# A decoder layer with four expert attentions: first score job of an expert ahead of the last value product of the one before

## The chip, the cores and the metric

The kernel runs on 8 cores of one Trainium2 chip, a batch element per core, with no traffic between the cores. The metric is the device time of the slowest core in microseconds.

## What is computed

A pre-norm decoder layer for 224 tokens of width 512: self-attention with two sets of keys and values, cross-attention on 750 context tokens, and a layer of four experts, each an attention of its own. The change lies in the experts:

```python
for e in range(e_total):                         # 4 experts
    member = (top2 == e).any(-1)                 # router's two best
    q, k, v = xg @ wq[e] + bq[e], xg @ wk[e] + bk[e], xg @ wv[e] + bv[e]
    att = jnp.einsum('bqhd,bkhd->bhqk', q, k) * 0.5          # 16 heads of 32
    att = jnp.where(validg[:, None, None, :], att, -1e9)
    att = jax.nn.softmax(att, axis=-1)
    y = jnp.einsum('bhqk,bkhd->bqhd', att, v) @ wo[e] + bo[e]
    out = out.at[bidx, order].add(wg[..., None] * y)
```

## The kernel before

Each engine has its own list of work, written out by hand, and the lists meet only in semaphores. Before the experts come the two attentions and the router. From there on (`experts`, L1145) TensorE goes through the experts e = 0 to 3, and each expert has these steps:

- Score jobs `scores(e, j)`, j = 0 to 3 (L1469 to L1491): queries against keys for 8 of the 16 heads (a pair of head groups m = 2·pair, 2·pair + 1) and one half of the tokens. They write `st`, all four score banks of PSUM, so there is one job at a time: the next waits until VectorE has read the maxima (`score_read`). The very first, j = 0, waits instead for the last exponential of the expert before (`exp_done`), which read the same banks.
- `maxima(e, j)` on VectorE (L1372): a reduction of a score job, written as negative maxima. `turn(e, pair)` (L1493) transposes them into `pv[0]`, and `max_rows` (L1380) copies them out as rows.
- `score_tile(e, i)`, i = 0 to 3 (L1505): the scores once more, keys by queries, less the maxima. ScalarE takes their exponentials (`exps`, L1278, instruction L1284).
- `value_tile(e, i)` (L1527, matmuls L1545): exponentials times values and times ones, for the two head groups of the pair i // 2. Group m writes bank `pv[m % 2]`. i = 0 and 1 fill groups 0 and 1, i = 2 and 3 fill groups 2 and 3. Before a bank is written anew, the divide that read it must be done (`o_ready`).
- `divide(e, m)` on VectorE (L1409 to L1419): four chained instructions per head group, a reciprocal of the sums, the product, and its split into two halves in `o_split`.
- `do("e.out0")` and `do("e.out1")` (L138 by way of `pe_output`): the output product of expert e, from `o_split`, for each half of the tokens. It waits for all four divides of that expert. `add_output` (L1400) on VectorE adds it to the result.

Work of the neighbouring experts is laid beside the score jobs by the table `beside` (L1166): behind scores(e,0) come the query jobs q0 and q1 of expert e+1 for e = 1 and 2, and behind scores(e,2) the output product `out0` of expert e-1. Expert 3 has no next one. Its table is `[[], ["2.out0"], ["2.out1"], []]`: nothing behind scores(3,0), and `2.out0` directly behind scores(3,1), ahead of scores(3,2) and of the transposition of the maxima.

At a boundary between two experts TensorE's list reads: value_tile(e-1,2), value_tile(e-1,3), scores(e,0), the jobs beside it, scores(e,1). VectorE's list reads: divide(e-1,0), divide(e-1,1), values(e,1), divide(e-1,2), divide(e-1,3), maxima(e,0), maxima(e,1), max_rows(e,0).

The waits of the transposition, the first reader of what the divides leave, and of the output product:

```python
def turn(e, pair):
    pe.wait_ge(score_read, turns * e + QT * (pair + 1))
    ...
    elif e:
        pe.wait_ge(o_ready, M * e - 1)      # divide(e - 1, 2) done
...
    elif what == "out":
        pe.wait_ge(o_ready, M * (e + 1))    # divide(e, 3) done
```

Of the kernel before, what the change touches and what calls it, by code (L numbers as in the profile page):

```python
# [24 lines left out]
M = KC  # L25
# [42 lines left out]
def wait_read(eng, ring, job):  # L68

    eng.wait_ge(ring.freed(job), ring.at[job] // NA + 1)  # L70
# [1074 lines left out]
def experts(nc, c, weights, bq_in, bk_in, bv_in, bo_in, out):  # L1145
# [4 lines left out]
    with ExitStack() as ctx:  # L1150
# [6 lines left out]
        last = E - 1  # L1157
        pairs = M // 2
        turns = QT * pairs
# [67 lines left out]
        def rows_of(r):  # L1227
            return slice(HD * r, HD * (r + 1))

        with nc.Block() as block:  # L1230
# [97 lines left out]
            def _(dve):  # L1328
# [43 lines left out]
                def maxima(e, j):  # L1372

                    pair, q = divmod(j, QT)
                    dve.wait_ge(score_ready, turns * e + j + 1)
                    dve.tensor_reduce(neg_max[:, q, :, 2 * pair:2 * pair + 2],  # L1376
                                      c.st_all[0:T, :, 0:2 * L].rearrange("p r (a n) -> p r a n", a=2),
                                      AX.X, ALU.max, negate=True).then_inc(score_read, 1)

                def max_rows(e, pair):  # L1380

                    dve.wait_ge(max_turned, pairs * e + pair + 1)
                    dve.tensor_copy(max_row[:, pair, :], c.pv[0][:, 0:L]).then_inc(max_copied, 1)

                def values(e, q):

                    job = f"{e}.v{q}"
                    wait_done(dve, ring, job)
                    dve.tensor_tensor(v[:, e % 2, q, :], ring.bank(job)[0:T, :], bv[:, e, :], ALU.add
                                      ).then_inc(ring.freed(job), 1)  # L1390

                def add_output_bias(e):

                    for q in range(QT):
                        if e:
                            wait_read(dve, ring, f"{e - 1}.out{q}")
                        dve.scalar_tensor_tensor(out=c.x_sb[:, q, :], in0=bo[:, e, :], scalar=gate[:, e, q:q + 1],
                                                 in1=c.x_sb[:, q, :], op0=ALU.mult, op1=ALU.add).then_inc(bo_added, 1)

                def add_output(e, q):  # L1400

                    job = f"{e}.out{q}"
                    dve.wait_ge(bo_added, QT * e + (q + 1))
                    wait_done(dve, ring, job)
                    dve.scalar_tensor_tensor(out=c.x_sb[:, q, :], in0=ring.bank(job)[0:T, :],
                                             scalar=gate[:, e, q:q + 1], in1=c.x_sb[:, q, :],
                                             op0=ALU.mult, op1=ALU.add).then_inc(ring.freed(job), 1)

                def divide(e, m):  # L1409

                    bank = c.pv[m % NPV]
                    high, low = o_split[:, 0, m, :], o_split[:, 1, m, :]
                    pair, a = divmod(m, 2)
                    dve.wait_ge(p_used, 2 * (turns * e + QT * (pair + 1) - 1) + a + 1)
                    chain.link(dve.reciprocal(recip[:], bank[:, L:2 * L]))  # L1415

                    chain.link(dve.tensor_tensor(bank[:, 0:L], recip[:], bank[:, 0:L], ALU.mult))  # L1417
                    chain.link(dve.tensor_copy(high, bank[:, 0:L]))  # L1418
                    o_chain.link(dve.tensor_tensor(low, bank[:, 0:L], high.bitcast(F32), ALU.subtract))  # L1419
# [2 lines left out]
                values(0, 1)  # L1422
                for e in range(E):
                    maxima(e, 0)
                    maxima(e, 1)
                    max_rows(e, 0)
                    if e == last:
                        add_output(e - 1, 0)
                    maxima(e, 2)
                    if 0 < e < last:  # L1430
                        add_output(e - 1, 0)
                    maxima(e, 3)
                    if e:
                        add_output(e - 1, 1)
                    max_rows(e, 1)
                    add_output_bias(e)
                    if e < last:
                        values(e + 1, 0)
                    divide(e, 0)
                    divide(e, 1)  # L1440
                    if e < last:
                        values(e + 1, 1)
                    divide(e, 2)
                    divide(e, 3)
                for q in range(QT):
                    add_output(last, q)

# [1 line left out]
            def _(pe):  # L1449
# [19 lines left out]
                def scores(e, j):  # L1469

                    pair, q = divmod(j, QT)
                    n = turns * e + j
                    if j == 0:
                        pe.wait_ge(gate_ready, 1)
                        pe.wait_ge(qk_ready, len(early) * (e + 1))
                        for job in early[1::2]:
                            wait_read(pe, ring, f"{e}.{job}")
                        if e:
                            pe.wait_ge(exp_done, n)
                    else:  # L1480
                        pe.wait_ge(score_read, n)
                    for a in range(2):
                        m = 2 * pair + a
                        for r in range(R):
                            pe.matmul(c.st_all[0:T, r, a * L:(a + 1) * L],  # L1485
                                      qk["q"][rows_of(r), e % 2, m, q * T:(q + 1) * T],
                                      qk["k"][rows_of(r), e % 2, m, :], start=True, stop=False)
                        for r in range(R):
                            mm = pe.matmul(c.st_all[0:T, r, a * L:(a + 1) * L], picks[rows_of(r), 0, :],  # L1489
                                           mask_row[rows_of(r), e, :], start=False, stop=True)  # L1490
                    mm.then_inc(score_ready, 1)  # L1491
# [35 lines left out]
                def value_tile(e, i):  # L1527

                    pair, t = divmod(i, QT)
                    n = turns * e + i  # L1530
                    if i == 0:
                        pe.wait_ge(max_copied, pairs * (e + 1))
                        for q in range(QT):
                            wait_read(pe, ring, f"{e}.v{q}")
                    pe.wait_ge(exp_done, n + 1)
                    for a in range(2):
                        m = 2 * pair + a
                        g = M * e + m
                        if t == 0 and g >= NPV:
                            pe.wait_ge(o_ready, g - NPV + 1)  # L1540
                        for sums in range(2):
                            for r in range(R):
                                head = R * m + r
                                left = c.ones[0:T, :] if sums else v[:, e % 2, t, head * HD:(head + 1) * HD]
                                mm = pe.matmul(c.pv[m % NPV][rows_of(r), sums * L:(sums + 1) * L], left,  # L1545
                                               p_sb[0:T, n % slots, r, a, :], start=(t == 0 and not sums),
                                               stop=(t == QT - 1), skip_group_check=True)
                        mm.then_inc(p_used, 1)
# [21 lines left out]
                for e in range(E):  # L1570
                    for j in range(turns):
                        scores(e, j)
                        if j == QT:
                            turn(e, 0)
                        for job in beside[e][j]:
                            do(job)
                    score_tile(e, 0)
                    turn(e, 1)
                    if e < last:
                        do(f"{e + 1}.v0")  # L1580
                    for i in range(1, turns):
                        score_tile(e, i)
                        if i == turns - 1 and e < last:
                            do(f"{e + 1}.v1")
                        value_tile(e, i - 1)
                    value_tile(e, turns - 1)
                for q in range(QT):
                    do(f"{last}.out{q}")

# [91 lines left out]
```

## Time and profile before

| | us |
|---|---|
| runs shown | 426.42, 440.2, 423.33 |
| median | 426.42 |
| profiled execution | 423.47 |
| its span, slowest core (5) | 421.7 |
| its span, fastest core (4) | 412.1 |
| experts on core 5, first score job to the end | 248.1 to 421.7 |

| engine, core 5 | busy us | share of the span |
|---|---|---|
| TensorE, matmuls | 369.6 | 88% |
| VectorE | 225.6 | 54% |
| ScalarE | 144.3 | 34% |
| GpSimd | 128.1 | 30% |

A share is a mean over the whole kernel. For this change the timeline says more: it lists the instructions of an engine in order of time, with the idle time ahead of each and what ended it. Windows give the busy time of every engine and TensorE's granted clock in a stretch, where 1.00 is 2.4 GHz and 0.50 is 1.2 GHz. In the rows, PE is TensorE, PEld its weight loads, DVE VectorE, ACT ScalarE and POOL GpSimd. A row merges neighbouring instructions of one kind, and "x8" is their number. Times are from one profiled execution, on core 5 where no other is named.

### The profile page before, as it was taken

Reading aid. Unit: us, or ns where it says so; the run is one execution under the profiler, and the core shown is the slowest. Engines: PE = TensorE matmul, PEld = TensorE weight load, DVE = VectorE, ACT = ScalarE, POOL = GpSimd, SP = SyncE. Lnnn points to the kernel's source line nnn. Section 1 sums busy time; section 2 is a strip of 40 time slices with the busy share of each in tenths; the row PEclk is TensorE's granted clock in tenths of the full one; section 3 lists DMA queues with packets and bytes.
Section 4 is the critical chain, followed back from the end, with each engine's and each line's share of the span. In section 5 each row is a group of like instructions: output and inputs, shape, how many; then the busy total and the mean of one; then the engine's idle time right before and its main releaser. Section 6 shows DMA issues by size and latency. Waiting matters only on the chain. (4 is left out here: it accounts for less than half of the span.)

```text
span 421.7 us, 7406 instructions; the slowest of 8 cores (412.1 to 421.7 us)
## 1 busy us (share of the span) xinstructions
PE 369.6 (88%) x3206; PEld 262.9 (62%) x3206; DVE 225.6 (54%) x344; ACT 144.3 (34%) x160; POOL 128.1 (30%) x74
## 2 busy tenths in 40 slices
PE   1799999999989898889876999999999999496756
PEld 1797766666438455555525989768867886264424
DVE  4563469167653495462366235286558654844451
ACT  1633200435331104334608473643263126003400
POOL 3005015343002003333507889534364004000300
PEclk9999999999999899687995999999999999876858
DMA  7988795000596502024007966524400000000001
GB/s 217 343 291 200 179 286 173 3 2 2 102 213 129 131 2 100 2 101 164 40 0 198 299 238 227 129 88 101 101 2 2 2 2 2 2 0 2 2 0 44
DMA packets 10864, 43.39 MB, mean 103 GB/s; under 512 B 2704, under 2 KB 3184, under 8 KB 7280
## 3 DMA queue, kind: packets, MB, share of 16 engines
q1 hardware_dynamic: 10448, 41.54, 34.6%
q0 software_dynamic: 384, 1.38, 1.5%
q8 instruction: 25, 0.41, 0.4%
q14 instruction: 7, 0.06, 0.0%
HBM read 32.22 MB, written 0.46 MB: 77 GB/s over the span
## 5 line engine op out<-in xcount | busy, mean ns | idle before, releaser
L1253 POOL TENSOR_TENSOR e_w_low<-w,e_w_high 128x2048 fp32r<-128x2048 f32 x16 | 73.5, 4604 | 97.3 <-ACT e_w_high L1264 97.3
L138 PE MATMUL bank<-e_xnt,e_w_high 128*128 128x224 f32 x256 | 46.2, 285 | 0.7 <-POOL e_w_low L1253 0.7
L1284 ACT ACTIVATE e_p<-st,e_mask 112x1792 f32<-112x1792 f32 x16 | 28.1, 1756 | 50.5 <-PE st L1523 50.5
L138 PEld LDWEIGHTS bank<-e_xnt,e_w_high 128*128 128x128 f32 x256 | 40.6, 199 | 2.4 <-issue 2.2
L1376 DVE TENSOR_REDUCE e_neg_max<-st 112x8 f32<-112x1792 f32 x16 | 32.4, 2022 | 16.5 <-PE st L1489 16.4
L1415 DVE RECIPROCAL e_recip<-pv 128x224 f32<-128x224 f32 x16 | 24.9, 1557 | 28.1 <-PE pv L1545 27.8
L924 DVE TENSOR_REDUCE neg_max<-st 112x1 f32<-112x752 f32 x32 | 29.1, 938 | 20.0 <-PE st L1051 20.0
L138 PE MATMUL bank<-e_xnt,e_w_low 128*128 128x224 f32 x128 | 35.9, 281 | 0.0
L1264 ACT CAST e_w_high<-w 128x2048 fp32r<-128x2048 f32 x16 | 30.3, 1899 | 7.4 <-PE bank L138 4.9
L138 PE MATMUL bank<-e_w_high,e_o_split 128*112 128x512 f32 x64 | 23.6, 434 | 4.5 <-issue 4.5
L1051 PE MATMUL st<-x_k_stack,q_stack 96*112 96x376 f32 x64 | 21.4, 431 | 4.7 <-DVE neg_max L924 4.2
L138 PEld LDWEIGHTS bank<-e_xnt,e_w_low 128*128 128x128 f32 x128 | 25.4, 199 | 0.0
L1485 PE MATMUL st<-e_k,e_q 32*112 32x224 f32 x256 | 19.0, 385 | 7.1 <-DVE e_neg_max L1376 7.1
L1519 PE MATMUL st<-e_q,e_k 32*112 32x224 f32 x256 | 20.3, 406 | 4.9 <-ACT e_p L1284 2.7
L705 POOL TENSOR_TENSOR x_k_high<-x_k_raw 125x896 f32<-125x896 f32 x6 | 12.5, 2090 | 37.5 <-ACT x_k_raw L785 37.5
L982 PE MATMUL bank<-w,x_ctx 128*125 128x512 f32 x48 | 23.7, 621 | 0.0
L978 PE MATMUL bank<-x_ctx,w 128*128 128x375 f32 x64 | 23.4, 480 | 0.0
L785 ACT ACTIVATE x_k_raw<-st 125x896 f32<-125x896 f32 x18 | 16.5, 917 | 19.3 <-PE st L1083 19.3
L1545 PE MATMUL pv<-e_p,e_v 112*32 112x224 f32 x256 | 20.3, 393 | 2.7 <-DVE e_o_split L1419 2.7
L138 PE MATMUL bank<-e_w_high,e_xnt 128*112 128x512 f32 x64 | 21.6, 402 | 0.0
L1051 PEld LDWEIGHTS st<-x_k_stack,q_stack 96*112 96x112 f32 x64 | 10.6, 198 | 16.7 <-DVE neg_max L924 12.2
L1545 PE MATMUL pv<-e_p,ones 112*32 112x224 f32 x256 | 20.1, 388 | 0.0
(191 smaller groups left out, 741.4 us busy)
## 6 DMA issues: line engine op xcount, KB each, us to landing
w<-in_e_w_q SPq DMA_DIRECT2D x4, 1024.0 KB, 6.5
w<-in_e_w_k SPq DMA_DIRECT2D x4, 1024.0 KB, 5.7
w<-in_e_w_v SPq DMA_DIRECT2D x4, 1024.0 KB, 5.2
w<-in_e_w_out SPq DMA_DIRECT2D x16, 256.0 KB, 5.6
x_k_stack<-x_k_high SPq DMA_DIRECT2D x8, 375.0 KB, 6.7
x_ctx<-in_ctx_t SPq DMA_DIRECT2D x1, 1500.0 KB, 23.4
x_k_stack<-x_k_raw SPq DMA_DIRECT2D x4, 375.0 KB, 6.5
w<-in_a_w_q SPq DMA_DIRECT2D x1, 1024.0 KB, 8.3
```

The lines of the kernel that those rows point to most:

```text
L138: mm = pe.matmul(o, a, b, start=(i == 0), stop=(i == len(products) - 1))
L924: dve.tensor_reduce(c.neg_max[:, 0, q, M * r + m:M * r + m + 1], c.st[job_slot(i)][0:T, :, 0:CHUNK], AX.XY, ALU.max, negate=True).then_inc ...
L978: mm = pe.matmul(bank[:, 0:HALF], x_w["k"][:, k, m * 128:(m + 1) * 128], ctx_sb[:, k, part], start=(k == 0), stop=last)
L982: mm = pe.matmul(bank[0:CK, :], ctx_sb[:, k, j * CK:(j + 1) * CK], x_w["v"][:, k, :], start=(k == 0), stop=last)
L1051: mm = pe.matmul(c.st[job_slot(k)][0:T, h, 0:CHUNK], q_stack[0:SPLIT_ROWS, r, m, q * T:(q + 1) * T], k_stack[0:SPLIT_ROWS, r, m, h * (C - ...
L1253: pool.tensor_tensor(w_low[:, i], c.w[:, RAW_SLOTS[j % RAWS], :, :], w_high[:, i].bitcast(F32), ALU.subtract).then_inc(w_ready, 1)
L1264: act.copy(w_high[:, i], c.w[:, RAW_SLOTS[j % RAWS], :, :]).then_inc(w_rounded, 1)
L1284: act.activation(p_sb[0:T, n % slots].rearrange("p r a n -> p r (a n)"), c.st_all[0:T, :, 0:2 * L], ACT.Exp, bias=mask[:, e, i % QT:i % QT ...
L1376: dve.tensor_reduce(neg_max[:, q, :, 2 * pair:2 * pair + 2], c.st_all[0:T, :, 0:2 * L].rearrange("p r (a n) -> p r a n", a=2), AX.X, ALU.m ...
L1415: chain.link(dve.reciprocal(recip[:], bank[:, L:2 * L]))
L1519: pe.matmul(c.st_all[0:T, r, a * L:(a + 1) * L], qk["k"][rows_of(r), e % 2, m, t * T:(t + 1) * T], qk["q"][rows_of(r), e % 2, m, :], start ...
L1545: mm = pe.matmul(c.pv[m % NPV][rows_of(r), sums * L:(sums + 1) * L], left, p_sb[0:T, n % slots, r, a, :], start=(t == 0 and not sums), sto ...
```

## The change

On TensorE, scores(e,0) of the experts 1 to 3 is issued ahead of value_tile(e-1,3) instead of behind it. On VectorE, maxima(e,0) is issued ahead of divide(e-1,2), and maxima(e,1) between divide(e-1,2) and divide(e-1,3). The last expert's value tile and divides stay where they were. Waits, buffers and instructions are the same.

```diff
@@ VectorE
                 for e in range(E):
                     maxima(e, 0)
+                    if e:
+                        divide(e - 1, 2)
                     maxima(e, 1)
+                    if e:
+                        divide(e - 1, 3)
                     max_rows(e, 0)
...
                     divide(e, 1)
                     if e < last:
                         values(e + 1, 1)
-                    divide(e, 2)
-                    divide(e, 3)
+                for m in range(2, M):
+                    divide(last, m)
                 for q in range(QT):
                     add_output(last, q)
@@ TensorE
                 for e in range(E):
                     for j in range(turns):
                         scores(e, j)
+                        if j == 0 and e:
+                            value_tile(e - 1, turns - 1)
                         if j == QT:
                             turn(e, 0)
...
                         value_tile(e, i - 1)
-                    value_tile(e, turns - 1)
+                value_tile(last, turns - 1)
                 for q in range(QT):
                     do(f"{last}.out{q}")
```

## Rows read from the trace of the kernel before

**Rows 1.** Head line of the page.

```profile
span 421.7 us, 7406 instructions; the slowest of 8 cores (412.1 to 421.7 us)
```

**Rows 2.** Page, part 1: busy us (share of the span) xinstructions.

```profile
PE 369.6 (88%) x3206; PEld 262.9 (62%) x3206; DVE 225.6 (54%) x344; ACT 144.3 (34%) x160; POOL 128.1 (30%) x74
```

**Rows 3.** Waits of core 5, 248 to 421: us in total, times, longest.

```profile
PE st L1485 <- DVE e_neg_max L1376: 7.1, 4, 6.0
```

**Rows 4.** Windows: length, busy PE, PEld, DVE, ACT, POOL, granted clock, DMA share, GB/s.

```profile
283.50:363.50 80.00, 78.37 (x936) 61.49 (x936) 48.80 (x57) 29.39 (x29) 25.01 (x6) 1.00 0.12 28
363.50:366.50 3.00, 0.05 (x4) 0.00 (x0) 2.86 (x5) 0.00 (x0) 0.00 (x0) 1.00 0.00 0
369.50:373.00 3.50, 3.48 (x27) 2.68 (x28) 1.21 (x1) 0.00 (x0) 0.00 (x0) 0.50 0.00 0
373.50:375.40 1.90, 1.90 (x12) 1.19 (x10) 0.31 (x1) 0.00 (x0) 0.00 (x0) 1.00 0.00 0
394.00:400.50 6.50, 4.34 (x88) 2.61 (x80) 4.84 (x7) 3.51 (x2) 0.00 (x0) 1.00 0.01 3
373.50:418.00 44.50, 33.33 (x321) 21.52 (x319) 19.38 (x26) 8.80 (x5) 4.52 (x1) 0.73 0.02 6
```

**Rows 5.** TensorE's timeline: start us, us, engine line op, [idle before <-releaser].

```profile
369.52 1.10 PE L1485 MATMUL st<-e_k,e_q 32*112 32x224 f32 x8 [5.97 <-DVE e_neg_max L1376]
...
371.68 0.77 PE L138 MATMUL bank<-e_w_high,e_o_split 128*112 128x512 f32 x1
...
375.38 0.65 PE L1485 MATMUL st<-e_k,e_q 32*112 32x224 f32 x8
...
398.44 0.59 PE L1545 MATMUL pv<-e_p,e_v 112*32 112x224 f32 x8 [0.86 <-DVE e_o_split L1419]
```

**Rows 6.** TensorE's timeline, 280 to 284.

```profile
280.55 0.56 PE L1545 MATMUL pv<-e_p,e_v 112*32 112x224 f32 x8
...
282.18 0.65 PE L1485 MATMUL st<-e_k,e_q 32*112 32x224 f32 x8
...
283.34 0.37 PE L138 MATMUL bank<-e_xnt,e_w_high 128*128 128x224 f32 x1
```

**Rows 7.** VectorE's timeline; in brackets idle before and its releaser.

```profile
281.56 1.56 DVE L1415 RECIPROCAL e_recip<-pv 128x224 f32<-128x224 f32 x1 [1.12 <-PE pv L1545]
...
290.66 2.02 DVE L1376 TENSOR_REDUCE e_neg_max<-st 112x8 f32<-112x1792 f32 x1 [1.33 <-PE st L1489]
```

**Rows 8.** TensorE's timeline, 289 to 298.

```profile
289.38 0.65 PE L1485 MATMUL st<-e_k,e_q 32*112 32x224 f32 x8 [0.42 <-DVE e_neg_max L1376]
...
294.75 0.46 PE L138 MATMUL bank<-e_w_high,e_o_split 128*112 128x512 f32 x1
...
297.60 0.38 PE L138 MATMUL bank<-e_xnt,e_w_high 128*128 128x224 f32 x2
```

**Rows 9.** VectorE's timeline, 361 to 374.

```profile
361.70 1.56 DVE L1415 RECIPROCAL e_recip<-pv 128x224 f32<-128x224 f32 x1 [1.13 <-PE pv L1545]
...
367.44 2.02 DVE L1376 TENSOR_REDUCE e_neg_max<-st 112x8 f32<-112x1792 f32 x1
371.79 2.02 DVE L1376 TENSOR_REDUCE e_neg_max<-st 112x8 f32<-112x1792 f32 x1 [2.32 <-PE st L1489]
```

**Rows 10.** ScalarE's timeline: the last exponential of expert 0.

```profile
276.17 1.76 ACT L1284 ACTIVATE e_p<-st,e_mask 112x1792 f32<-112x1792 f32 x1 [1.33 <-PE st L1523]
```

**Rows 11.** TensorE's timeline: output product of expert 1.

```profile
334.83 0.46 PE L138 MATMUL bank<-e_w_high,e_o_split 128*112 128x512 f32 x1
```

**Rows 12.** VectorE's timeline on core 5, 381 to 419.

```profile
381.30 2.02 DVE L1376 TENSOR_REDUCE e_neg_max<-st 112x8 f32<-112x1792 f32 x1 [1.33 <-PE st L1489]
...
418.08 0.75 DVE L1405 SCALAR_TENSOR_TENSOR x_sb<-bank,e_gate,x_sb 112x512 f32<-112x512 f32 x1 [2.00 <-PE bank L138]
```

**Rows 13.** VectorE's timeline on core 0, 383 to 417.

```profile
383.25 2.02 DVE L1376 TENSOR_REDUCE e_neg_max<-st 112x8 f32<-112x1792 f32 x1 [1.33 <-PE st L1489]
...
416.99 0.75 DVE L1405 SCALAR_TENSOR_TENSOR x_sb<-bank,e_gate,x_sb 112x512 f32<-112x512 f32 x1 [1.97 <-PE bank L138]
```

## The prediction

> **What bounds the kernel now.** I began with the head of the page. All eight cores run the same program on a batch element each and span 412.1 to 421.7 us [rows 1]. Everything below is read on core 5, the slowest. The page's summary then says which engine is full: TensorE is busy for 88% of the span and VectorE for 54% [rows 2]. The waits say who holds whom from 248 us on: TensorE's score products waited four times for VectorE's maxima, 7.1 us in all, 6.0 of them in one place [rows 3]. The windows place the rest. From 283.5 to 363.5 us, experts 1 and 2, TensorE is busy for 78.37 of 80 us: there it is the bound. From 363.5 to 369.5 it does nothing while VectorE works on [rows 4, 5]. The granted clock, 1.00 (2.4 GHz) up to 366.5, stands at 0.50 (1.2 GHz) when TensorE starts again, and is at 1.00 once more from 373.5 [rows 4]. So there are two kinds of boundary between experts. At the two middle ones (0 to 1, 1 to 2) two query jobs lie behind the first score job and cover VectorE's divides. At the last one (2 to 3) nothing covers them.
>
> **The change, part by part.** No instruction is added or removed. TensorE issues scores(e,0) before value_tile(e-1,3). VectorE's order at a boundary was divide 2, divide 3, maxima 0, maxima 1, row maxima. It becomes maxima 0, divide 2, maxima 1, divide 3, row maxima. No DMA is moved and SP and GpSimd keep their order. No wait is written anew, but two jobs now stand behind other things. The row maxima (L1383) are queued behind divide 3. And the output product `out0` of the expert before (L138), which needs all four divides (`o_ready >= M*(e+1)`), now needs a divide that is queued behind maxima(e,1).
>
> *Prices.* A score job occupies TensorE for 1.16 us (282.18 to the next product, 283.34), a value tile for about 1.6 (280.55 to 282.18) [rows 6]. From the start of a score job to the start of its maxima it is 1.28 us (289.38 to 290.66), and the maxima take 2.02, 2.05 to the next piece of VectorE [rows 7, 8]. A divide, from the start of one to the next, takes 2.87 us (two from 361.70 to 367.44) [rows 9].
>
> *Middle boundary, 0 to 1.* scores(1,0) takes the slot of the value tile, 280.55. Its sources are there: the last exponential, which reads the same PSUM, ended at 277.93 [rows 10]. The value tile follows at 281.71. The first maxima start at 280.55 + 1.28 = 281.83, since VectorE has been free since 280.44 (281.56 less its idle of 1.12) [rows 7]. They end at 283.88, and divide 2 runs to 286.75. Its sum was ready long before that. The query jobs end where they ended (289.38 less the idle of 0.42, and a step of 0.03 between jobs: 288.99), as the work ahead of them is only swapped. scores(1,1), which waited 0.42 us for the maxima, goes at 288.99 instead of 289.38: a gain of 0.39 [rows 8]. Its maxima run from 290.27 to 292.3, and only then comes divide 3, to 295.2. `out0` went at 294.75 and now waits until 295.23: **+0.48 us** [rows 8]. What is queued behind it on TensorE is a key job and scores(1,3), so the bound engine is later by that much to the end of the expert. The row maxima, which came 0.27 us behind the start of `out0`, end up behind divide 3 as well, 0.2 us later, and their next reader comes a whole key job later. The idle before `out0` (294.4 to 295.2) is 0.8 us; the idle of 0.86 us ahead of 398.44 lies in a stretch that is at 1.00 throughout [rows 4, 5].
>
> *Middle boundary, 1 to 2.* The same by the same steps, 40.08 us later: `out0` goes at 335.3 instead of 334.83, **+0.45** [rows 11].
>
> *Last boundary, 2 to 3* (in the times of before). Divide 2 started 1.01 us behind the start of the value tile at the boundary 0 to 1 (281.56, 280.55), so here the tile started at 361.70 - 1.01 = 360.69, and this is where scores(3,0) goes now [rows 6, 7, 9]. The first maxima start at 360.69 + 1.28 = 361.97 and release TensorE 2.08 us later (367.44 to 369.52), at 364.05. scores(3,1) starts there, 5.47 us earlier than at 369.52, at full clock [rows 5]. But behind it in TensorE's order stands `out0`, and scores(3,2) stands behind `out0`. VectorE does the same four pieces as before without a gap: maxima to 364.02, divide 2 to 366.89, maxima to 368.94, divide 3 to 371.81. Before, divide 3 ended at 367.44; now **4.37 us later** [rows 9]. `out0` went at 371.68 and goes at 371.84, as if nothing had been gained. TensorE has 0.58 us idle, a job of 1.16, and then 6.6 us idle. Behind the idle of 5.97 us the clock stood at 0.50 [rows 4, 5], so I take `out0` to start at half clock. Its twelve products took 2.85 us at full clock (294.75 to 297.60) [rows 8], 0.24 each. A score job took 2.16 us at half clock (369.52 to 371.68) against 1.16, a factor of 1.86, so all twelve at half clock are 5.3 us, 0.44 each. Before, 3.8 us passed from the restart at 369.52 to the rise of the clock between 373.0 and 373.5, and 2.2 of them lay ahead of `out0`, which then took 3.70 us. I take 3.8 us again: 8.6 products at half clock and 3.4 at full are 4.6 us, so scores(3,2) starts at 376.44 instead of 375.38: **+1.1**. The bounds are -0.7 (all at full clock) and +1.8 (all at half).
>
> One rule of the Trainium skill bears on this. The rows show scores(3,2) start at 375.38, when `out0` is through, and not at 373.8, when its own input was ready, the maxima that started at 371.79 [rows 5, 9]. The Trainium skill, PSUM — Partial Sum Buffer, section Engine vs sequencer instructions, says that VectorE's queue is strictly first in, first out and that matmuls start and complete in program order. By that rule, nothing slips past the waiting `out0`, and the sum stands as above. Without it, scores(3,2) could follow the second maxima at 368.96, 6.4 us early. The rows of this trace agree with the rule.
>
> *Sum.* 0.48 + 0.45 + 1.1 = **+2.0 us**, bounds +0.2 and +2.7. Downstream the instructions are the same, but where the clock stands low is not. From the last maxima to the last addition of the output it is 36.8 us on core 5 (381.30 to 418.08) and 33.7 on core 0 (383.25 to 416.99), with the same instructions, because the half-clock stretches lie otherwise [rows 12, 13]. A shift of 2.0 us can move core 5 to the shorter pattern (-3.0) or another core to the longer one (+3.0). I take none in the sum and both in the range.
>
> **The rivals.**
> *The intended gain comes through.* scores(3,1) is 5.47 us early, and 0.39 is gained twice: 6.25 us, or 423.47 - 6.25 = 417.2. It needs `out0` not to stand between scores(3,1) and scores(3,2), and the code puts it there. 3%.
> *The clock gives it back.* The job at 364.06 comes in the middle of the idle stretch, and the last expert's stretches at half clock fall better: the order costs +0.9 at the middle boundaries, -0.7 at the last, -3.0 behind it, together -2.8, so 420.7 against the profiled 423.47, 422 on the level of the forecast below. For it speaks that core 0 already has the shorter tail, against it that core 0 makes its last addition only 1.1 us before core 5 and does not gain [rows 12, 13]. 15%.
> *Nothing moves.* `out0` at the middle boundaries is hidden and the last one is a draw: it needs a divide that is 0.5 us shorter than its 2.87, on rows that repeat to 0.01 us. 8%.
> *Slower, beyond 2%.* After the 6.6 us idle, the clock stays at 0.50 to the end of the kernel. From 373.5 to 418 the mean clock was 0.73, so 46% of 44.5 us, 20.5, were at full clock, and TensorE was busy for three quarters of it, 15 us [rows 4]. By the factor of 1.86 that is +13 if all of it is on the path, and about +10 as some lies beside the divides: 424.9 + 2.0 + 10 = 437. It decides if the granted clock is still 0.50 when scores(3,3) starts. Against it: behind the restart at 369.52 it was at 1.00 within 4 us. 3%.
> The forecast itself, divide 3 as the new holder of `out0` and a loss of a few us: 71%.
>
> **The numbers.** The profiled execution took 423.47 us around its span of 421.7. Its sum is 423.47 + 2.0 = 425.5. The runs shown are 423.33, 426.42 and 440.2, with the median at 426.42. The profiled one lies at the lower end, so I put the forecast on the mean of the two lower runs, 424.9 + 2.0 = **426.9 us**. The range goes from the lowest run with the good clock case (423.33 - 2.8, about **421**) to the median with the upper bound and the longer tail (426.42 + 2.7 + 3.0, about **432**). It holds the forecast, the clock rival and the draw, except for their ends. 2% is 8.5 us, about what a measurement of this kernel can tell from no change. Only the first rival comes near that (6.25 us) on the fast side, and only the last one passes it on the slow side: faster 0.02, same 0.93, slower 0.05 (the last rival and the far end of a longer tail).
>
> **What would show it.** In the changed profile: VectorE's order maxima, divide, maxima, divide at each boundary; TensorE's wait for the maxima ahead of L1485 down from 7.1 us to under 1.5 for the boundaries; a new wait of L138 for L1419 (divide) of about 0.8 us twice and 6.6 us once; `out0` of expert 2 at half clock, for 4 to 5 us; the start of expert 3's third score job about 2 us later relative to the first maxima of expert 0. The prediction is wrong if L138 waits for no divide, if the clock is at 1.00 when that `out0` starts, or if the tail from the last maxima differs from both 33.7 and 36.8 us.

## The result and the profile after

| | before | changed |
|---|---|---|
| median of 21 runs, us | 424.04 | 425.16 |
| lowest and highest, us | 419.81 to 440.2 | 421.66 to 430.28 |
| profiled execution, us | 423.47 | 424.06 |
| its spans, fastest and slowest core, us | 412.1, 421.7 | 415.3, 422.2 |

The ratio changed to before is 1.0059, with a 95% interval of 1.003 to 1.0087: slower by 2.5 us, and the interval leaves out 1, but it is well within 2%. In some executions the cores of a die run at a lower granted clock (0.80 to 0.81 on cores 0 to 3 in one of e10, 0.98 on the others) and the time is longer: the ratios of this document leave such executions out, the medians of the table count them (424.04 to 425.16, only 1.1 us), and the profiles of e6 and e10 are of such executions, with some cores late into the experts. The head of the changed page and its part 1 (slowest core 6; [rows 1, 2]):

```profile
span 422.2 us, 7406 instructions; the slowest of 8 cores (415.3 to 422.2 us)
...
PE 367.6 (87%) x3206; PEld 262.8 (62%) x3206; DVE 225.0 (53%) x344; ACT 144.3 (34%) x160; POOL 128.0 (30%) x74
```

The total says little, since the cores enter the experts at different times (first maxima at 242.7 to 251.2 us in the kernel before, 243.3 to 249.9 in the changed one). The experts themselves repeat to a few hundredths. So I cut them at the fourth maxima of each expert on VectorE, each behind the first output product of the expert before, and at the last addition of the output. Medians of the eight cores, in us; each entry is a difference of two starts in VectorE's timeline, and medians of parts need not add up to the median of the whole:

| kernel | 0 to 1 | 1 to 2 | 2 to 3 | tail to the last addition | all | tail, least and most |
|---|---|---|---|---|---|---|
| before | 40.08 | 40.04 | 39.91 | 33.77 | 153.81 | 33.74, 36.78 |
| changed | 40.56 | 40.53 | 41.12 | 34.41 | 156.62 | 34.19, 35.38 |
| e1_tensor_only | 41.38 | 41.34 | 41.43 | 34.14 | 159.96 | 33.76, 36.67 |
| e2_vector_only | 40.43 | 40.38 | 42.75 | 34.89 | 158.43 | 33.79, 35.78 |
| e3_divide3_first | 39.72 | 39.68 | 39.08 | 34.82 | 153.31 | 33.83, 35.84 |
| e4_filler | 40.56 | 40.53 | 38.94 | 35.40 | 155.43 | 34.02, 36.60 |
| e5_output_later | 40.56 | 40.51 | 36.42 | 32.80 | 150.28 | 32.78, 32.83 |
| e6_output_later_mixed | 39.72 | 39.69 | 35.57 | 34.40 | 149.39 | 34.36, 35.08 |
| e7_d3_first_warm | 39.74 | 39.69 | 36.96 | 30.21 | 146.60 | 30.20, 30.25 |
| e8_all | 39.72 | 39.69 | 34.23 | 30.88 | 144.52 | 30.85, 30.92 |
| e9_before_warm | 40.08 | 40.03 | 37.86 | 30.20 | 148.18 | 30.20, 30.25 |
| e10_changed_warm | 40.56 | 40.53 | 38.94 | 30.24 | 150.28 | 30.20, 30.25 |

The expectations count from the first maxima of expert 0, 12.25 us earlier in most cores. That first stretch took up to 14.5 us on some cores of e1, e2, e3, e4 and e10, in code that no kernel here changes, so it is left out. In e6 and e10 the stretches above agree on all cores but one or two.

The change costs 0.48, 0.49, 1.21 and 0.64 us, 2.8 in all. VectorE's timeline on core 6 of the changed kernel, at the boundary 0 to 1 and from the last boundary on (start, us, engine, line, in brackets the idle before):

```profile
282.57 2.02 DVE L1376 TENSOR_REDUCE e_neg_max<-st 112x8 f32<-112x1792 f32 x1 [1.51 <-PE st L1493]
284.51 1.55 DVE L1415 RECIPROCAL e_recip<-pv 128x224 f32<-128x224 f32 x1
...
291.00 2.02 DVE L1376 TENSOR_REDUCE e_neg_max<-st 112x8 f32<-112x1792 f32 x1 [3.66 <-PE st L1493]
292.94 1.55 DVE L1415 RECIPROCAL e_recip<-pv 128x224 f32<-128x224 f32 x1
...
295.81 0.39 DVE L1383 CAST e_max_row<-pv 128x224 fp32r<-128x224 f32 x1
...
363.59 2.02 DVE L1376 TENSOR_REDUCE e_neg_max<-st 112x8 f32<-112x1792 f32 x1 [1.50 <-PE st L1493]
365.53 1.55 DVE L1415 RECIPROCAL e_recip<-pv 128x224 f32<-128x224 f32 x1
...
368.39 2.02 DVE L1376 TENSOR_REDUCE e_neg_max<-st 112x8 f32<-112x1792 f32 x1
370.33 1.54 DVE L1415 RECIPROCAL e_recip<-pv 128x224 f32<-128x224 f32 x1
...
384.37 2.02 DVE L1376 TENSOR_REDUCE e_neg_max<-st 112x8 f32<-112x1792 f32 x1 [1.33 <-PE st L1493]
...
418.77 0.75 DVE L1405 SCALAR_TENSOR_TENSOR x_sb<-bank,e_gate,x_sb 112x512 f32<-112x512 f32 x1 [2.00 <-PE bank L138]
```

The order is the new one: maxima, divide, maxima, divide. At the last boundary it is dense from 363.59 to 373.2, as [rows 9] was with the divides in front. The first score job of expert 3 is early, as meant. TensorE in the same kernel: the output products of experts 0 and 1, the second score job of expert 3, then the output product of expert 2 and scores(3,2):

```profile
295.87 0.45 PE L138 MATMUL bank<-e_w_high,e_o_split 128*112 128x512 f32 x1 [0.61 <-issue]
...
336.38 0.46 PE L138 MATMUL bank<-e_w_high,e_o_split 128*112 128x512 f32 x1 [0.61 <-issue]
...
365.67 0.65 PE L1489 MATMUL st<-e_k,e_q 32*112 32x224 f32 x8 [0.47 <-DVE e_neg_max L1376]
...
373.26 0.74 PE L138 MATMUL bank<-e_w_high,e_o_split 128*112 128x512 f32 x1 [6.36 <-issue]
...
378.38 0.46 PE L1489 MATMUL st<-e_k,e_q 32*112 32x224 f32 x4
```

The product of expert 0 waits 0.61 us where it did not wait at all [rows 8], the one of expert 1 the same. One thing more happens at the middle boundaries. The work ahead of the query jobs, two value tiles and the first score job, is only swapped, but it takes longer: 4.35 us before (278.99 to 283.34) and 4.47 us now (279.64 to 284.11), 4.32 to 4.36 against 4.46 to 4.50 on the eight cores. The score job between the two value tiles, on core 6:

```profile
281.29 0.65 PE L1489 MATMUL st<-e_k,e_q 32*112 32x224 f32 x8
...
282.45 0.59 PE L1549 MATMUL pv<-e_p,e_v 112*32 112x224 f32 x8
```

At the last boundary the second score job of expert 3 starts after 0.47 us idle, instead of after 5.97 [rows 5]. Then 6.36 us pass idle, until divide 3 is through, and the product takes 5.12 us, against 3.70 in [rows 5]. The 3.70 of core 5 is the shortest of the eight cores: the product took 3.70 to 4.12 us before, and takes 4.87 to 5.30 us in the changed kernel. Counted from the fourth maxima of expert 2, the product starts at 30.0 us in both kernels (29.93 to 29.97 before, 30.01 to 30.02 changed). The view puts these three idles down to "issue": the releaser is divide 3, which ends just ahead of each. The windows show the clock around it (columns as in group 4): 1.00 at the early score job, 0.53 in the product, and from 378.0 on 1.00 again.

```profile
365.20:366.50 1.30, 0.83 (x24) 0.83 (x24) 1.30 (x2) 0.00 (x0) 0.00 (x0) 1.00 0.00 0
373.30:378.30 5.00, 5.00 (x12) 3.41 (x12) 0.00 (x0) 0.00 (x0) 0.00 (x0) 0.53 0.00 0
...
377.00:378.00 1.00, 1.00 (x3) 0.69 (x3) 0.00 (x0) 0.00 (x0) 0.00 (x0) 0.50 0.00 0
378.00:379.00 1.00, 1.00 (x18) 0.62 (x20) 0.00 (x0) 0.00 (x0) 0.00 (x0) 0.99 0.00 0
...
378.40:383.00 4.60, 4.31 (x39) 3.11 (x38) 2.94 (x3) 0.00 (x0) 0.00 (x0) 1.00 0.00 0
```

So TensorE's waits for maxima ahead of score jobs went from 7.1 us [rows 3] to under 1, and a new one took their place:

```profile
PE bank L138 <- issue: 12.8, 4, 6.4
```

The fourth of these is the output product of the last expert, which had 4.45 us of it before.

### The profile page after: what moved, and what is told of

It reads as the page before. It is cut to its first block and busy times, and to the rows that moved or that the text cites. A ratio compares the mean times of both kernels' runs of the same rounds, so it can differ in the third digit from the quotient of the medians.

```text
span 422.2 us, 7406 instructions; the slowest of 8 cores (415.3 to 422.2 us)
## 1 busy us (share of the span) xinstructions
PE 367.6 (87%) x3206; PEld 262.8 (62%) x3206; DVE 225.0 (53%) x344; ACT 144.3 (34%) x160; POOL 128.0 (30%) x74
## 5 line engine op out<-in xcount | busy, mean ns | idle before, releaser
L138 PE MATMUL bank<-e_w_high,e_o_split 128*112 128x512 f32 x64 | 24.9, 456 | 12.8 <-issue 12.8
L138 PEld LDWEIGHTS bank<-e_w_high,e_o_split 128*112 128x112 f32 x64 | 13.2, 207 | 18.4 <-issue 14.2
L1523 PE MATMUL st<-e_q,e_k 32*112 32x224 f32 x256 | 19.1, 386 | 5.2 <-ACT e_p L1284 2.9
L1549 PE MATMUL pv<-e_p,e_v 112*32 112x224 f32 x256 | 19.2, 373 | 2.7 <-DVE e_o_split L1419 2.7
L294 DVE TENSOR_REDUCE neg_max<-st 112x4 f32<-112x896 f32 x16 | 17.1, 1087 | 6.7 <-PE st L166 6.3
```

The costliest lines, as they stand in the source:

```text
L138: mm = pe.matmul(o, a, b, start=(i == 0), stop=(i == len(products) - 1))
L1523: pe.matmul(c.st_all[0:T, r, a * L:(a + 1) * L], qk["k"][rows_of(r), e % 2, m, t * T:(t + 1) * T], qk["q"][rows_of(r), e % 2, m, :], start ...
```

## The experiments

Theory: TensorE's early score job is worth nothing while divide 3 stands behind the second maxima and the output product, which needs divide 3, stands ahead of the third score job. Rivals: the early score job itself costs; or VectorE's chain sets the pace anyhow; or the loss is the clock's alone.

**Each half alone.** e1_tensor_only keeps the new order on TensorE and takes the one on VectorE back:

```diff
                     maxima(e, 0)
-                    if e:
-                        divide(e - 1, 2)
                     maxima(e, 1)
-                    if e:
-                        divide(e - 1, 3)
...
+                    divide(e, 2)
+                    divide(e, 3)
-                for m in range(2, M):
-                    divide(last, m)
```

> Only TensorE's part of the change: scores(e,0) ahead of value_tile(e-1,3), VectorE's order as before. Measure: from the first maxima of expert 0 to the last addition of the output (166.1 us on seven cores before, 168.9 in the median of the changed kernel). My theory (the order of VectorE's list decides): the value tile is a score job later, so divide 2 starts 1.16 us later at each boundary, and with it the maxima and scores(e,1): 3 x 1.16 = +3.5 us, interval 169.5. Rival (the score job placed early is what costs, through the output product): this kernel is as slow as the changed one at the middle boundaries (+0.5 each), interval 168.9. TensorE's wait ahead of scores(e,1) is 1.6, 1.6 and 5.9 us by the theory, and near 0 by the rival.

Measured: +1.30, +1.30 and +1.5 us at the boundaries; ratio to before 1.0041 (0.9975 to 1.0107), which tells nothing by itself. TensorE on core 0 at the boundary 0 to 1:

```profile
291.91 0.65 PE L1485 MATMUL st<-e_k,e_q 32*112 32x224 f32 x8 [1.58 <-DVE e_neg_max L1376]
```

The second score job waits 1.58 us for the maxima, as the theory has it and not the rival. The wait at the last boundary is 7.13 us, not the 5.9 expected. The expected 1.16 us per boundary were low by 0.14, about the price of the swap above. The changed kernel has the same 0.14: its first maxima come at 282.57, 32.63 us behind those of expert 0 (249.94), and the forecast has 281.83 - 249.34 = 32.49. The whole missed by more: 159.96 + 12.25 = 172.2 us against the 169.5 expected. Cores 4 to 6 had a tail of 36.5 to 36.7 us and cores 2 and 7 one middle boundary 1.6 us longer than the others; the remaining three cores took 157.8 to 158.2, or 170.0 to 170.4.

e2_vector_only is the opposite half:

```diff
                         scores(e, j)
-                        if j == 0 and e:
-                            value_tile(e - 1, turns - 1)
...
-                value_tile(last, turns - 1)
+                    value_tile(e, turns - 1)
```

> Only VectorE's part of the change: the maxima ahead of divides 2 and 3, TensorE's order as before. My theory (divide 3 behind the second maxima holds the output product): the middle boundaries cost +0.48 us each as in the changed kernel, since scores(e,1) starts when the query jobs are through in both; the last boundary costs 1.6 us more than in the changed kernel, since its chain of four pieces on VectorE starts a value tile later. Interval from the first maxima of expert 0 to the last addition: 170.5 us (168.9 changed, 166.1 before). Rival (TensorE's order is what costs): 166 to 167 us.

Measured: +0.35 and +0.34 at the middle, where +0.48 was expected, +2.84 at the last boundary, 1.63 more than in the changed kernel: one value tile, as expected. 158.43 + 12.25 = 170.7 against the 170.5 expected; ratio 1.0053 (0.9997 to 1.0108). So VectorE's order costs by itself. TensorE's early score job, given that order, costs 0.13 us at each middle boundary (the swap again: on core 0 scores(1,1) starts 27.31 us behind the fourth maxima of expert 0, and 27.46 in the changed kernel) and gives 1.6 us back at the last one. Neither half is a gain alone.

**Divide 3 ahead of the second maxima.**

```diff
                     if e:
                         divide(e - 1, 2)
+                        divide(e - 1, 3)
                     maxima(e, 1)
-                    if e:
-                        divide(e - 1, 3)
```

> The changed kernel with divide 3 ahead of the second maxima: maxima 0, divide 2, divide 3, maxima 1. My theory: at the middle boundaries divide 3 ends before the second maxima are due, the output product waits for nothing and 0.39 us are gained each; at the last boundary divide 3 ends 2.05 us earlier than in the changed kernel and the output product starts 2.0 us earlier, at half clock or not. Interval first maxima to last addition 162.5 to 165.5 us against 166.1 before and 168.9 changed; no wait of the output product for a divide at the middle boundaries, one of 4.6 us at the last. Rival (the score job ahead of the value tile costs by itself, whatever VectorE's order): 168 us or more.

Measured: 39.72 and 39.68 at the middle, 0.36 less than before and 0.84 less than changed, for one divide moved by one place, and the output product of expert 0 waits for nothing (core 2). In all it is 153.31 + 12.25 = 165.6 us, just above the 162.5 to 165.5 expected. VectorE on core 2 at the last boundary, and TensorE's output product:

```profile
361.14 2.02 DVE L1376 TENSOR_REDUCE e_neg_max<-st 112x8 f32<-112x1792 f32 x1 [1.50 <-PE st L1492]
363.09 1.55 DVE L1415 RECIPROCAL e_recip<-pv 128x224 f32<-128x224 f32 x1
...
365.95 1.56 DVE L1415 RECIPROCAL e_recip<-pv 128x224 f32<-128x224 f32 x1
...
368.82 2.02 DVE L1376 TENSOR_REDUCE e_neg_max<-st 112x8 f32<-112x1792 f32 x1
```

```profile
368.89 0.74 PE L138 MATMUL bank<-e_w_high,e_o_split 128*112 128x512 f32 x1 [4.43 <-issue]
```

The idle ahead of the product is 4.43 us instead of 6.36. The last boundary takes 38.3 to 39.7 us, and the tail 33.8 to 35.8, by core. The sum is 153.31 (151.5 to 155.0), and the times of whole runs (420.42 to 433.29) don't tell it from before. The cause of the middle losses is shown by this run: divide 3 behind the second maxima.

**The output product out of the way.** e5_output_later leaves VectorE's order of divides as changed and moves the two output products of expert 2:

```diff
-  last: [[], [f"{last - 1}.out0"], [f"{last - 1}.out1"], []]}
+  last: [[], [], [f"{last - 1}.out0"], [f"{last - 1}.out1"]]}
...
-                    if e == last:
-                        add_output(e - 1, 0)
                     maxima(e, 2)
-                    if 0 < e < last:
+                    if e:
                         add_output(e - 1, 0)
```

> The changed kernel with the two output products of expert 2 one place later: out0 behind scores(3,2) and the transposition, out1 behind scores(3,3), and their additions on VectorE placed as for the other experts. My theory (the output product that waits for divide 3 stands ahead of scores(3,2), and that takes away the gain): scores(3,2) now follows the second maxima at once, 7 to 9 us earlier than in the changed kernel, and the boundary to the last expert, from the fourth maxima of expert 2 to the fourth of expert 3, takes 34.6 us with full clock at the product and 37.1 with half clock, against 41.1 changed and 39.9 before. The middle boundaries stay at 40.5. Rival (VectorE's own chain, four pieces and the row maxima, sets the pace of that boundary whatever stands on TensorE): 39 us or more.

Measured: the last boundary takes 36.42 us, 4.7 less than changed and 3.5 less than before; ratio to before 0.9889 (0.9843 to 0.9935). TensorE on core 2, the third score job and the product, and VectorE's cuts on the same core (fourth maxima of experts 2 and 3, last addition):

```profile
370.06 0.68 PE L1487 MATMUL st<-e_k,e_q 32*112 32x224 f32 x8 [3.57 <-DVE e_neg_max L1376]
...
372.85 0.74 PE L138 MATMUL bank<-e_w_high,e_o_split 128*112 128x512 f32 x1 [0.43 <-issue]
```

```profile
342.84 2.02 DVE L1376 TENSOR_REDUCE e_neg_max<-st 112x8 f32<-112x1792 f32 x1 [3.02 <-PE st L1491]
...
379.14 2.02 DVE L1376 TENSOR_REDUCE e_neg_max<-st 112x8 f32<-112x1792 f32 x1 [0.34 <-PE st L1491]
...
411.95 0.75 DVE L1405 SCALAR_TENSOR_TENSOR x_sb<-bank,e_gate,x_sb 112x512 f32<-112x512 f32 x1 [2.00 <-PE bank L138]
```

The third score job now starts 4.8 us behind the second, 27.2 us behind the fourth maxima of expert 2 instead of the 35.1 on core 6 of the changed kernel: 7.9 us earlier, as expected (7 to 9). The product behind it waits 0.43 us here, up to 0.87 on other cores. At the last boundary, what the change was made for comes through once this product is moved. The product still starts at half clock (first two products 0.54 us apart). e6_output_later_mixed adds divide 3 ahead of the second maxima, at the middle boundaries only:

```diff
                     if e:
                         divide(e - 1, 2)
+                    if 0 < e < last:
+                        divide(e - 1, 3)
                     maxima(e, 1)
-                    if e:
+                    if e == last:
                         divide(e - 1, 3)
```

> As e5_output_later, and with divide 3 ahead of the second maxima at the boundaries to experts 1 and 2 alone. My theory: the middle boundaries are those of e3_divide3_first (39.7 us each against 40.5 changed), the last one that of e5_output_later; the interval from the fourth maxima of expert 0 to the last addition is 147 to 151 us, against 153.8 before and 156.6 changed. If the pieces depend on each other (rival), the last boundary differs from that of e5_output_later by more than the clock levels explain.

Measured: 149.39, within the 147 to 151 expected; ratio 0.9872 (0.976 to 0.9983). The middle is that of e3. The last boundary is 0.85 shorter and the tail 1.6 longer than in e5, though the order of work is the same there. The shorter boundary is the product's: it starts at the same place in both (30.0 us behind the fourth maxima of expert 2), but on core 2 it takes 4.3 us at a mean granted clock of 0.65 in e6 and 5.0 us at 0.55 in e5, and the boundary takes 35.60 and 36.30. What makes the tail longer stays open.

**The clock.** The next kernels put products that nobody reads into TensorE's idle stretches. In e4_filler there are 24 ahead of the waiting output product of expert 2, in its own PSUM bank:

```diff
                         for job in beside[e][j]:
+                            if e == last and j == 1:
+                                take_bank(pe, ring, job)
+                                for _ in range(2):
+                                    pe_products(pe, ring.bank(job)[0:T, :], ...)
                             do(job)
```

> The changed kernel with 24 products more on TensorE, of existing tiles into the PSUM bank of expert 2's first output product, ahead of it, in the idle stretch of 6.4 us of the last boundary (the output product then overwrites them). Theory (half clock makes the output product 5.1 us instead of 2.9): the granted clock stays at 1.00 there, the product starts when it did and takes 2.9 us, and scores(3,2) comes 2.3 us earlier; interval 166.6 us against 168.9, and as much as 1 us less or 2 more by where the later stretches at half clock fall. Rival (the clock does not hang on the idle, or 24 products push the output product later): 168.9 us or more.

Measured: the last boundary goes from 41.12 to 38.94 us, the same on all cores. The product takes 2.9 us again (core 0, its first and last row):

```profile
374.27 0.46 PE L138 MATMUL bank<-e_w_high,e_o_split 128*112 128x512 f32 x1 [0.61 <-issue]
...
376.89 0.40 PE L138 MATMUL bank<-e_w_high,e_o_split 128*112 128x512 f32 x1
```

That is 2.2 us less, as the theory has it. But the tail is 1.0 longer (34.0 to 36.6), and the whole 1.2 shorter. The mean granted clock over the tail was 0.80 on six cores of the changed kernel and 0.71 on two; here it is 0.80 on three, 0.76 and 0.71 on one each, and 0.67 on three, those with the tails of 36.4 to 36.6 us. The ratio to before is 1.0011 (0.9943 to 1.008). e7_d3_first_warm fills every stretch of the last expert, on top of e3:

```diff
+  def warm(job, n):
+      take_bank(pe, ring, job)
+      for _ in range(n):
+          pe.matmul(ring.bank(job)[0:T, :], xnt[:, 0, 0, 0:T], w_high[:, 2, 0, :], start=True, stop=True)
```

> e3_divide3_first with products that nobody reads in the idle stretches of TensorE in the last expert (18, 8, 4, 3, 6 and 20 of them, into the PSUM bank of an output product that overwrites them later). Theory (the stretches at half clock in the last expert are set off by idle TensorE, and they make its length differ between cores): the granted clock stays at 1.00 to the end, the last boundary takes 36.9 us against 38.3 to 39.7, the rest from the fourth maxima of expert 3 to the last addition 30 to 31.5 us against 33.8 to 35.8, and all eight cores agree within 0.3 us; in all 146 to 148 us from the fourth maxima of expert 0 to the last addition, against 153.8 before. Rival (the last expert is bound by its waits for VectorE and ScalarE, and the added products get in the way): 33 us or more behind the fourth maxima of expert 3.

Measured: 36.96 and 30.21 us, all cores within 0.07. The windows of core 0 (columns as in group 4) have the clock at 1.00 throughout:

```profile
360.00:380.00 20.00, 19.10 (x207) 13.02 (x206) 14.17 (x18) 0.00 (x0) 0.00 (x0) 1.00 0.00 1
380.00:410.00 30.00, 27.88 (x291) 18.55 (x291) 16.04 (x22) 8.71 (x5) 4.55 (x1) 1.00 0.03 9
```

The tail is 3.6 us shorter than before, with the same order of work in it and only its idle time filled. Ratio 0.9816 (0.97 to 0.9933). The same filling in the kernel before and in the changed one takes the clock out of the comparison:

> The kernel before with products that nobody reads in TensorE's idle stretches of the last expert (24 in the 6 us ahead of the second score job, then 8, 4, 3, 6 and 20). It takes the clock out of the comparison. Theory: the middle boundaries stay at 40.05, the last one goes from 39.9 to about 38.0 (second score job 1.0 and output product 0.85 us shorter at full clock), the rest is 30.2 us: 148.3 in all.

> The changed kernel with products that nobody reads in the same places (26 ahead of the waiting output product, then 8, 4, 3, 6 and 20). With the clock at 1.00 in both, what is left between this kernel and e9_before_warm is the order of work alone. Theory: 40.5, 40.5, 38.9 and 30.2 us, 150.2 in all, 1.9 us more than e9_before_warm: 2 x 0.48 at the middle boundaries and 0.9 at the last. Rival (the loss of the change at the last boundary and behind it is the clock's alone): the last boundary is the same or shorter than in e9_before_warm.

VectorE on core 0 of both, at the fourth maxima of expert 2, of expert 3, and the last addition, first the kernel before, then the changed one:

```profile
340.15 2.02 DVE L1376 TENSOR_REDUCE e_neg_max<-st 112x8 f32<-112x1792 f32 x1 [3.02 <-PE st L1494]
...
378.01 2.02 DVE L1376 TENSOR_REDUCE e_neg_max<-st 112x8 f32<-112x1792 f32 x1 [1.33 <-PE st L1494]
...
408.21 0.75 DVE L1405 SCALAR_TENSOR_TENSOR x_sb<-bank,e_gate,x_sb 112x512 f32<-112x512 f32 x1 [2.00 <-PE bank L138]
```

```profile
341.43 2.02 DVE L1376 TENSOR_REDUCE e_neg_max<-st 112x8 f32<-112x1792 f32 x1 [3.02 <-PE st L1498]
...
380.37 2.03 DVE L1376 TENSOR_REDUCE e_neg_max<-st 112x8 f32<-112x1792 f32 x1 [1.33 <-PE st L1498]
...
410.61 0.75 DVE L1405 SCALAR_TENSOR_TENSOR x_sb<-bank,e_gate,x_sb 112x512 f32<-112x512 f32 x1 [2.01 <-PE bank L138]
```

In both, the granted clock is 1.00 on all eight cores over the last boundary and the tail, and the added products hold nothing up at that boundary: TensorE is still idle for 0.27 us ahead of the second score job in e9, and for 0.21 us ahead of the output product in e10 (core 0 of each). At full clock the change costs 0.48, 0.50 and 1.08 us and nothing in the tail: 2.1 us by order alone. Without the filling it costs 2.8, so 0.7 are added where the clock is free to fall, 0.6 of them in the tail. The rival of a loss by the clock alone falls. At the last boundary the two cases are alike only in the sum, though: at full clock the output product starts 1.06 us later (28.95 and 30.01 us behind the fourth maxima of expert 2) and is as long as before, while in the kernels without filling it starts 0.07 us later and takes about 1.1 us longer. The whole times of these two (422.18 us in one execution of e9, 432.09 to 461.77 in three of e10) are left out of this.

**The best version.** e8_all is e6 with 14, 5, 4, 3, 6 and 20 such products:

```diff
+                        if e == last and j == 1:
+                            warm(f"{last - 1}.out0", 14)
                         for job in beside[e][j]:
+                            if job == f"{last - 1}.out0":
+                                warm(job, 5)
                             do(job)
```

> e6_output_later_mixed with products that nobody reads in TensorE's idle stretches of the last expert (14 behind the second score job, 5 ahead of the output product, then 4, 3, 6 and 20). Theory: the pieces add up. The middle boundaries stay at 39.7 us each, the last one goes from 35.6 to about 34 since the output product is at full clock, and the rest behind the fourth maxima of expert 3 is 30.2 to 30.5 us as in e7: 144 us from the fourth maxima of expert 0 to the last addition against 153.8 before, a ratio of 0.975. Rival (added products delay the waiting work behind them): 147 us or more.

Measured: 144.52 us, with a tail of 30.88 where 30.2 to 30.5 was expected. The ratio to before is 0.977 (0.9705 to 0.9834): faster, while the interval leaves open whether by more than 2%. VectorE on core 0, the four fourth maxima and the last addition:

```profile
262.17 2.02 DVE L1376 TENSOR_REDUCE e_neg_max<-st 112x8 f32<-112x1792 f32 x1 [1.53 <-PE st L1498]
...
301.90 2.02 DVE L1376 TENSOR_REDUCE e_neg_max<-st 112x8 f32<-112x1792 f32 x1 [3.02 <-PE st L1498]
...
341.58 2.02 DVE L1376 TENSOR_REDUCE e_neg_max<-st 112x8 f32<-112x1792 f32 x1 [3.02 <-PE st L1498]
...
375.84 2.03 DVE L1376 TENSOR_REDUCE e_neg_max<-st 112x8 f32<-112x1792 f32 x1 [0.35 <-PE st L1498]
...
406.69 0.75 DVE L1405 SCALAR_TENSOR_TENSOR x_sb<-bank,e_gate,x_sb 112x512 f32<-112x512 f32 x1 [2.00 <-PE bank L138]
```

## Why the prediction was right, and where it missed

- *Middle boundaries, +0.48 and +0.45.* Measured +0.48 and +0.49, with the product of the expert before as the one that waits. e3 shows that the cause is the one named. "The work ahead of them is only swapped" missed: the swap costs 0.13 or 0.14 us, as the result and e2 show. The idle ahead of the product is 0.61 us, not the 0.8 that I gave it. The pieces on VectorE behind it were shorter than summed (maxima to the next piece 1.94 us, not 2.05), and the two errors nearly cancel.
- *scores(3,1) 5.47 us early.* It starts after 0.47 us idle, at 1.00, and 5.4 us earlier, counted from the fourth maxima of expert 2. The start of the first was 0.14 late, and the chain of four pieces on VectorE was 0.2 shorter than summed (363.59 to 373.2 instead of 9.84 us), so the product starts where it was forecast with two small errors against each other.
- *`out0` as if nothing had been gained, at half clock.* Yes: 6.36 us idle against 6.6. This was the decisive step, and e5 shows it from the other side. The product took 5.12 us, not the 4.6 of the forecast: on core 6 the clock came back at 378.0, 4.7 us after the restart and not after 3.8. The last boundary's loss was 1.21 us instead of 1.1 by the medians. That this is so close is in part luck: the product of 3.70 us, read on core 5, took about 4.05 on most other cores, so the product was put too short both before and after the change, by 0.4 and 0.5 us.
- *Nothing behind it.* This term missed. I took 0 and it was +0.64 in the median. The tails of the changed kernel are 34.2 to 35.4, neither the 33.7 nor the 36.8 that I named as the two patterns, and the prediction itself named that as a sign of being wrong. e7, e9 and e10 show that the spread is the clock's and that work and order leave 30.2 us. The outlier of before, core 5 with 36.78, is gone: it has 34.19, and its whole stretch went from 156.49 to 156.16, so the core that the forecast was read on lost nothing. This is much of why the slowest core's span rose by only 0.5 us in these two profiles while the typical core lost 2.8; the cores' different times of entry are in it too.
- *Sum.* +2.0 against +2.5 by the ratio (1.3 to 3.7), 1.1 between the medians and 2.8 in the typical core. The time of 426.9 was 1.7 us high: 0.9 because I had put the forecast on the mean of two runs, 424.9, where 21 runs give a median of 424.04, and 0.9 because the medians moved by 1.1 and not 2.0. From profile to profile it would have been 425.5, for 424.06 measured.
- *The rivals.* "The intended gain comes through" needed the output product out of the way, and there it does at the last boundary (e5: 3.5 us less than before). "The clock gives it back" did not come as a whole: the product started at half clock, and the tail of the typical core grew. But its last part, the shorter tail, came on core 5 (36.78 to 34.19). "Slower, beyond 2%" did not come: the clock was at 1.00 from 378.4 on, and still when scores(3,3) started at 383.09. "Nothing moves" fell with the 0.61 us ahead of the products and the 0.48 us lost at the middle boundaries, the same on all cores.

The order rule from the Trainium skill (PSUM — Partial Sum Buffer, Engine vs sequencer instructions: VectorE's queue strictly first in first out, matmuls in program order) is borne out by these runs: on core 6 scores(3,2) started at 378.38, behind the product, although the second maxima, which it needs, had started at 368.39 and were through by the next piece at 370.33, and it started 4.8 us behind the second score job once the product was moved.

## What to carry to other kernels

When a job is moved ahead in one engine's list, follow what it pushes back: here a divide went behind the second maxima, and the one job that needs it stood ahead of the next score job on TensorE. Look for the latest input of every job that is queued between the early job and the work that it should speed up, and move that too. And where a stretch is made of waits, look at the clock as well: in this kernel's last expert it was worth 5.6 us (153.8 to 148.2), more than the best order tried without it (4.4, e6).

## What the runs showed of the hardware

- The same instructions in the tail took 30.2 us with TensorE's idle stretches filled and 33.7 to 36.8 us without, different by core and by kernel. With the clock at 1.00 the cores agree within 0.1 us.
- A filled stretch can move the half-clock stretches to a later place: e4 gained 2.2 us at the product and lost 1.0 in the tail, where the mean granted clock was 0.67 on three cores, lower than on any core of the changed kernel (0.71 and 0.80). Filling one stretch alone was worth half as much as it looked.
- e5 and e6 have the same order from the last boundary on, but 36.42 and 32.80 us against 35.57 and 34.40. On core 2 the boundary differs by 0.70 us, as much as the output product does (5.0 us at a mean granted clock of 0.55, 4.3 at 0.65). What sets these levels, and the two tails, stays open; it was not tried apart.
- Two value tiles and a score job took 4.35 us with the score job last and 4.47 with it between the tiles, at a granted clock of 1.00.
